# Norm steps of two token chunks placed inside the output projection of a windowed-attention kernel

**Profile.** The page is one execution under the profiler, slowest core; times in us unless marked ns, Lnnn a source line. Parts: engine busy times, 40 slices in busy tenths (PEclk is TensorE's granted clock), DMA queues, the critical chain, the costliest instruction groups (busy, mean ns, idle before and its releaser), DMA issues.

```text
span 6667.5 us, 237137 instructions
## 1 busy us (share of the span) xinstructions
PE 5779.9 (87%) x93708; PEld 3639.9 (55%) x93708; DVE 5242.0 (79%) x8749; ACT 4031.7 (60%) x6382; POOL 2282.8 (34%) x1995
## 2 busy tenths in 40 slices
PE   5888888888888888888888888888888888888887
PEld 3555555555555555555555565555555555555554
DVE  5787787787878877878778778787787787777877
ACT  3666666565666665665656656666566666665665
POOL 1233243342333433423323334233233342332333
PEclk9999999999999999999999999999999999999998
DMA  4434434434344344344443443434434434344342
GB/s 79 79 72 80 75 73 83 73 75 79 73 79 77 73 81 75 74 81 70 80 76 74 80 76 73 85 68 80 76 74 80 76 71 86 69 78 78 74 80 50
DMA packets 358573, 505.63 MB, mean 76 GB/s; under 512 B 93864, under 2 KB 270585, under 8 KB 351650
## 3 DMA queue, kind: packets, MB, share of 16 engines
q1 hardware_dynamic: 357794, 492.95, 41.0%
HBM read 133.62 MB, written 50.33 MB: 28 GB/s over the span
## 4 chain that ended last, share of the span: by engine, by line
PE 40%; issue 23%; DVE 14%; POOL 14%; ACT 8%; SPq 1%; POOLq 0%; DVEq 0%; DMA 0%; ACTq 0%
PE ps L349 18%; POOL x_lo L1110 6%; DVE arena L998 5%; PE ps L612 5%; PE ps L561 3%; PE ps L632 3%; POOL arena L1118 3%; DVE mx L975 3%; PE ps L555 2%; POOL z L1126 2%; POOL y_sb L1130 2%; DVE r L1059 2%; PE ps L597 2%; ACT lnv L767 2%; PE ps L529 2%
## 5 line engine op out<-in xcount | busy, mean ns | idle before, releaser
L975 DVE TENSOR_REDUCE mx<-ps 128x3 f32<-128x432 f32 x2048 | 1162.0, 601 | 325.2 <-PE ps L484 306.9
L1126 POOL TENSOR_TENSOR z<-y,bq 96x512 f16<-96x512 f16 x256 | 289.1, 1129 | 3165.2 <-ACT y L883 3156.0
L1118 POOL TENSOR_TENSOR arena<-arena 128x448 f16<-128x448 f32 (+1 forms) x1024 | 1220.4, 1214 | 397.8 <-ACT arena L832 396.7
L832 ACT ACTIVATE arena<-ps 128x1152 f32<-128x1152 f32 (+1 forms) x1024 | 942.4, 969 | 618.3 <-PE ps L529 606.6
L998 DVE TENSOR_TENSOR arena<-arena 128x704 f16<-128x704 f32 (+1 forms) x1024 | 1157.7, 1173 | 149.5 <-ACT arena L832 142.9
L805 ACT CAST arena<-ps 96x512 f16<-96x512 f32 (+2 forms) x1216 | 725.7, 602 | 856.7 <-PE ps L349 820.0
L954 DVE TENSOR_TENSOR arena<-ps,arena 96x512 f16<-96x512 f32 (+2 forms) x1216 | 785.9, 671 | 403.6 <-ACT arena L805 403.2
L484 PEld LDWEIGHTS ps<-k_stack,q_stack 106*64 106x64 f16 x12288 | 425.0, 112 | 935.3 <-DVE mx L975 620.2
L484 PE MATMUL ps<-k_stack,q_stack 106*64 106x144 f16 x12288 | 706.2, 239 | 56.2 <-DVE mx L975 21.9
L767 ACT ACTIVATE lnv<-ps,eps 96x512 f32<-96x512 f32 (+1 forms) x711 | 462.5, 650 | 428.1 <-PE ps L632 237.2
L555 PE MATMUL ps<-v_left,arena 128*64 128x132 f16 x6144 | 503.4, 246 | 236.1 <-POOL arena L1118 146.1
(11 more groups left out here) (117 smaller groups left out, 11612.3 us busy)
## 6 DMA issues: line engine op xcount, KB each, us to landing
q_stack<-arena SPq DMA_DIRECT2D x1920, 64.0 KB, 2.3
k_stack<-arena SPq DMA_DIRECT2D x1152, 99.0 KB, 4.2
x_in<-in_x_strips SPq DMA_DIRECT2D x390, 192.0 KB, 2.5
x_res<-in_x_queries SPq DMA_DIRECT2D x64, 768.0 KB, 5.8
y_strips<-y_sb SPq DMA_DIRECT2D x256, 192.0 KB, 2.2
q_stack<-arena SPq DMA_DIRECT2D x768, 48.0 KB
v_left<-v_tmp SPq DMA_DIRECT2D x512, 51.0 KB, 2.0
x_in<-in_x_strips SPq DMA_DIRECT2D x65, 36.0 KB, 2.9
```

Of the source, the lines that this page charges most:

```text
L832: activation(p32[q % NPS][:, cols].rearrange("p (b n) -> p b n", b=len(banks)), ps[:, banks[0]:banks[0] + len(banks), 0:H * 64], ACT.Exp). ...
L975: nc.vector.tensor_reduce(mx[g][:, 0:H * MP[g]].rearrange("p (g b h j) -> p g b h j", b=2, h=3, j=jg) [:, k // jg, half, :, k % jg], ps[:, ...
L1118: tt(p_lo[q % NPS][:, cols], p32[q % NPS][:, cols], hi[:, cols], ALU.subtract)\
```

**Old kernel.**

| | us |
|---|---|
| median of 3 runs | 6679.97 (6675.29 to 6680.07) |
| profiled execution, its own time | 6669.35 |
| span of the profile | 6667.5 |
| TensorE matmul busy | 5779.9 (87%) |
| VectorE busy | 5242.0 (79%) |
| ScalarE busy | 4031.7 (60%) |
| GpSimd busy | 2282.8 (34%) |

**Computes.**

```python
x = x + conv_attention(_ln_c(x), qkv_w, qkv_b, proj_w, proj_b, rel_height, rel_width)
# inside, last: out = einsum('oc,bchw->bohw', proj_w, out) + proj_b
t = _to_tokens(x)                          # 96 channels for each pixel

def _ln_t(v, eps=1e-5):
    m = jnp.mean(v, axis=-1, keepdims=True)
    s = jnp.var(v, axis=-1, keepdims=True)
    return (v - m) / jnp.sqrt(s + eps)

def _qlinear(x, W, b):
    y = q_acc(jnp.einsum('bsk,nk->bsn', q_mul(x), q_mul(W)))
    return q_acc(y + q_mul(b))
h = jax.nn.relu(_qlinear(_ln_t(t), W1, b1))   # 96 -> 384
t = t + _qlinear(h, W2, b2)                   # 384 -> 96
```

**Patch.** The centring, the variance, the reciprocal root and the multiply of token chunks 0 and 1 are issued inside `outp`, and `ffn` begins at step 2. `outp` transposes two groups, projects them, and then transposes and projects the other two; its third and fourth transposed groups have banks of their own. Four value chunks, where it was eight, go through four banks; the rest alternate between two. The fillers of `ffn` are spread over its four steps.

```diff
-FFN_F = (3, 1), (2, 1), (1, 2), (1, 2), (2, 2), (2, 2)
+FFN_F = (0, 0), (0, 0), (3, 1), (3, 3), (3, 3), (3, 2)
-        OT_BANK, OP_BANK = (3, 4, 3, 4), (7, 0, 1, 2)
+        OT_BANK, OP_BANK = (3, 4, 1, 2), (7, 0, 1, 2)
-        VAL_EARLY, EARLY_BANKS = 8, (*V_BANK, 0, 1)
+        VAL_EARLY, EARLY_BANKS = 4, (*V_BANK, 0, 1)
...
# TensorE: outp
-                for k in range(4):
-                    ... transposes of group k
-                    filler(i + 1, k)
-                for c in range(4):
-                    ... six matmuls of group c
-                    filler(i + 1, 4 + c)
+                outp_transpose(i, 0, with_next)
+                fill(0)
+                outp_transpose(i, 1, with_next)
+                fill(1)
+                outp_matmul(i, 0, with_next)
+                fill(2)
+                outp_matmul(i, 1, with_next)
+                fill(3)
+                outp_transpose(i, 2, with_next)
+                ffn_center(i, 0)
+                fill(4)
+                outp_transpose(i, 3, with_next)
+                ffn_center(i, 1)
+                fill(5)
+                outp_matmul(i, 2, with_next)
+                ffn_variance(i, 0)
+                fill(6)
+                outp_matmul(i, 3, with_next)
+                ffn_variance(i, 1)
+                fill(7)
...
# TensorE: ffn
-                for t in range(NQ + 2):
+                for t in range(2, NQ + 2):
                     fill(t, 0)
-                    if 0 <= t - 1 < NQ:
+                    if 3 <= t <= NQ:
                         ffn_variance(i, t - 1)
                     fill(t, 1)
+                    if t == 2:
+                        if with_next:
+                            pe.wait_ge(v_lo, nth(i + 1, VC, VAL_EARLY))
+                        ffn_center(i, t)
                     if 0 <= t - 2 < NQ:
                         ffn_hidden(i, t - 2, with_next)
-                    if t < NQ:
+                    if 2 < t < NQ:
                         ffn_center(i, t)
...
# ScalarE: outp
+                outp_high(i, 0)
+                fill(0)
+                outp_high(i, 1)
+                fill(1)
+                fill(2)
+                fill(3)
+                outp_high(i, 2)
+                ffn_square(i, 0)
+                fill(4)
+                outp_high(i, 3)
+                ffn_square(i, 1)
+                fill(5)
+                ffn_rstd(i, 0)
+                fill(6)
+                ffn_rstd(i, 1)
+                fill(7)
...
# ScalarE: ffn, steps 2 to 5
                     fill(t, 0)
+                    if 3 <= t <= NQ:
+                        ffn_rstd(i, t - 1)
                     fill(t, 1)
                     ... cast of the hidden group t - 2
                     if t < NQ:
+                        ffn_square(i, t)
...
# VectorE: outp
+                outp_low(i, 0)
+                fill(0)
+                outp_low(i, 1)
+                fill(1)
+                residual(i, 0)
+                fill(2)
+                residual(i, 1)
+                fill(3)
+                outp_low(i, 2)
+                fill(4)
+                outp_low(i, 3)
+                fill(5)
+                residual(i, 2)
+                ffn_tokens(i, 0)
+                fill(6)
+                residual(i, 3)
+                ffn_tokens(i, 1)
+                fill(7)
...
# VectorE: ffn
-                for t in range(NQ + 2):
+                for t in range(2, NQ + 2):
                     fill(t, 0)
                     if 0 <= t - 3 < NQ - 1:
                         ffn_hidden(i, t - 3)
-                    if 0 <= t - 1 < NQ:
+                    if 3 <= t <= NQ:
                         ffn_tokens(i, t - 1)
                     fill(t, 1)
```

More of the change, by code:

```diff
@@ L583, in attn, with outp_transpose @@
                         values(i, q - 1)
-            def outp(i, with_next=True):
[L586 to L590, removed]
-                for k in range(4):
[L592 to L600, removed]
+            def outp_transpose(i, k, with_next):
+                if with_next:
+                    pe.wait_ge(pj_lo, nth(i + 1, NP, chunk_in(OT_BANK[k]) + 1))
+                for j in range(4 * k, 4 * k + 4):
+                    last = nc.tensor.transpose(ps[:, OT_BANK[k], 128 * (j % 4):128 * (j % 4) + 128],
+                                               o_sb[:, 2 * j:2 * j + 2, :].rearrange("p w c -> p (w c)"),
+                                               ident[:, :])
+                last.then_inc(oT_psum, 1)
@@ new lines, in outp_matmul @@
+            def outp_matmul(i, c, with_next):
+                g, e = divmod(c, 2)
+                if e == 0:
+                    pe.wait_ge(oT_lo_done, nth(i, 4, 2 * g + 2))
+                if with_next:
+                    pe.wait_ge(pj_lo, nth(i + 1, NP, chunk_in(OP_BANK[c]) + 1))
+                n = 0
+                for ab in range(2):
+                    heads = slice(64 * ab, 64 * ab + 64)
+                    for w, o in ((wp_hi, oT_hi), (wp_lo, oT_hi), (wp_hi, oT_lo)):
+                        last = mm(ps[0:C, OP_BANK[c], :], w[:, e, ab, :], o[:, 8 * g:8 * g + 8, heads],
+                                  start=n == 0, stop=n == 5)
+                        n += 1
+                last.then_inc(op_psum, 1)
@@ L601, in outp, with fill @@
+            def outp(i, with_next=True):
+                def fill(k):
                     if with_next:
                         filler(i + 1, k)
-                for c in range(4):
[L604 to L616, removed]
-                        filler(i + 1, 4 + c)
+                pe.wait_ge(pv_out, nth(i, QUADS, QUADS))
+                outp_transpose(i, 0, with_next)
[18 more added lines that the diff above has]
+                fill(7)
@@ L638, in ffn_hidden @@
                     pe.wait_ge(f_h16, nth(i, NQ, f))
-                elif with_next:
-                    pe.wait_ge(v_lo, nth(i + 1, VC, VAL_EARLY))
                 for m in range(MC):
@@ L835, in attn, with outp_high, ffn_square, ffn_rstd @@
                         maxima(i, 1)
+            def outp_high(i, k):
+                act.wait_ge(oT_psum, nth(i, 4, k + 1))
+                copy(oT_hi[:, 4 * k:4 * k + 4, :], ps[:, OT_BANK[k], :].rearrange("p (j t) -> p j t", t=128))\
+                    .then_inc(oT_hi_done, 1)
+            def ffn_square(i, f):
+                act.wait_ge(f_xc, nth(i, NQ, f + 1))
+                if f >= 2:
+                    act.wait_ge(f_var, nth(i, NQ, f - 1))
+                activation(sq[0:C, f % 2, :], ps[0:C, F_XC[f % 2], :], ACT.Square).then_inc(f_sq, 1)
+            def ffn_rstd(i, f):
+                act.wait_ge(f_var, nth(i, NQ, f + 1))
+                if f >= 1:
+                    act.wait_ge(f_rstd, nth(i, NQ, f))
+                if f >= 2:
+                    act.wait_ge(f_t8, nth(i, NQ, f - 1))
+                ln_rstd_of(ps[0:C, F_VY, :], N, 1, f % 2, f_log, f_rstd, nth(i, NQ, f + 1))
             def outp(i, with_next=True):
[L838 to L841, removed]
+                def fill(k):
                     if with_next:
                         filler(i + 1, k)
-                if with_next:
-                    for c in range(4):
-                        filler(i + 1, 4 + c)
+                outp_high(i, 0)
[14 more added lines that the diff above has]
+                fill(7)
             def ffn(i, with_next=True):
@@ L851, in fill @@
                         filler(i + 1, k)
-                for t in range(NQ + 2):
+                for t in range(2, NQ + 2):
                     fill(t, 0)
-                    if 0 <= t - 1 < NQ:
[L856 to L862, removed]
-                    fill(t, 1)
[L864 to L869, removed]
-                    if t < NQ:
[L871 to L875, removed]
+                    if 3 <= t <= NQ:
+                        ffn_rstd(i, t - 1)
+                    fill(t, 1)
+                    f = t - 2
+                    act.wait_ge(f_h, nth(i, NQ, f + 1))
+                    if f >= 1:
+                        act.wait_ge(f_r16, nth(i, NQ, f))
+                    copy(h16[:, :, :], ps[:, F_H:F_H + MC, :]).then_inc(f_h16, 1)
+                    if t < NQ:
+                        ffn_square(i, t)
                     if 0 <= t - 3 < NQ - 1:
@@ L1026, in attn, with outp_low, residual, fill @@
                         heads_out(i, q - 1)
+            def outp_low(i, k):
+                dve.wait_ge(oT_hi_done, nth(i, 4, k + 1))
+                tt(oT_lo[:, 4 * k:4 * k + 4, :], ps[:, OT_BANK[k], :].rearrange("p (j t) -> p j t", t=128),
+                   oT_hi[:, 4 * k:4 * k + 4, :], ALU.subtract).then_inc(oT_lo_done, 1)
+            def residual(i, c):
+                dve.wait_ge(op_psum, nth(i, 4, c + 1))
+                dve.wait_ge(xres_loaded, 16 * nth(i, 1, 1))
+                g, e = c // 2, c % 2
+                nc.vector.scalar_tensor_tensor(
+                    out=res_out[:, g, e], in0=ps[0:C, OP_BANK[c], :].rearrange("p (k t) -> p k t", t=64),
```

(4 more changed lines are left out.)

**Estimate beforehand.** The prediction took full TensorE to bound the output projection and VectorE the first value chunks behind it. Its terms, 3.6 + 0.5 - 1.0 = 3.1 us slower for each of 63 strips, 195 us on 6680 us, gave 6875 us, range 6740 to 6980.

**Effect.** The edit cost 6.6% of the run time.

The changed kernel took 7119.22 us (median of four runs, 7112.05 to 7119.45), against 6677.63 us for the kernel before on the same chip: the ratio is 1.0664, with a 95% interval from 1.0651 to 1.0677. That is 441.6 us, or 7.0 us for each of the 63 strips in the loop. The prediction had the direction, but its 6875 us and its upper bound of 6980 us were both too low.

What follows compares the result with a forecast made beforehand.

Steps and rivals of the forecast that it cites:

- the norm work in a stage without free TensorE time: Output projection: TensorE, busy 14.70 of 14.70 us, takes in two centring and two variance matmuls; the stage grows about 3.6 us.
- 3.6 us of matmuls: Output projection: two pairs of centring and variance passes, about 0.9 us of TensorE per pair of passes, lengthen it 3.6 us.
- 0.5 us of waits: Output projection: last chunk's subtract stands behind the second token chunk's logarithm, exponential and multiply; 0.5 us added per strip.
- the value chunks' waits: After the projection: chunk 6 waits behind hidden cast and square, chunk 9 behind VectorE's first hidden group; about 2 us each.
- I expect this part to take about 28 us, not 25: Second value chunk to VectorE's last hidden conversion: 29 us before, loses 3.6 us, but tighter orders keep it about 28.
- the term of -1.0 us: Second value chunk to VectorE's last hidden conversion: entered in the per-strip sum as 1.0 us shorter.
- again stands behind a hidden group: Last two steps: all eleven pair maxima alternate between two banks, a maximum waiting behind a hidden group; no separate size given.
- The other side: After projection: hidden matmuls start about 5 us sooner, rest shrinks to 24 us, 0.5 us gained per strip, 6648 us; chance of faster 0.14.

**Why the prediction was right in direction and wrong in size.**

**The main cause.** The slowdown of 441 us (6677.6 to 7119.2 us) has as its largest part the place that the change gave to the pair maxima: 214 or 215 us, about half. With the ten value chunks ahead of the first hidden group, and with the projection in halves and the moved norm steps held fixed, the eleven maxima were put into the last two steps as 3, 3, 3, 2 instead of 1, 2, 2, 2, 2, 2 over three steps. That cost 214 us with four banks for the first eight value chunks (6794.3 to 7008.2 us), and 215 us with two banks from the fifth on (6889.4 to 7104.3 us). Most of it hangs on a single place: one maximum taken from there gave 168 us back. The maxima alternate between two banks, and at the second place of step 4 VectorE comes only after a hidden group and a token multiply. The third maximum there finds both banks taken. This is from the timeline of the changed kernel, all engines, weight loads left out (start, us, engine, line, operation):

```profile
3067.82 1.84 DVE L1117 TENSOR_SCALAR r<-h,bq 128x512 f16<-128x512 f16 x3
...
3068.21 0.57 PE L484 MATMUL ps<-k_stack,q_stack 106*64 106x144 f16 x12
...
3069.76 0.96 DVE L1124 CAST h<-r 128x1536 fp8e5<-128x1536 f16 x1
3070.64 0.68 DVE L1109 TENSOR_TENSOR t<-ps,rstd 96x512 fp8e5<-96x512 f32 x1
3071.24 1.11 DVE L1013 TENSOR_REDUCE mx<-ps 128x3 f32<-128x432 f32 x2
3071.89 0.57 PE L484 MATMUL ps<-k_stack,q_stack 106*64 106x144 f16 x6 [3.11 <-DVE mx L1013]
3072.39 1.46 PE L657 MATMUL ps<-t,w1q 128*128 128x512 fp8e5 x3
...
3073.89 1.44 ACT L911 CAST h<-ps 128x1536 f16<-128x1536 f32 x1 [4.21 <-PE ps L657]
```

Two maxima (12 matmuls) go out at once, the third waits 3.11 us, and the hidden matmuls behind it, which need nothing from it, start only at 3072.39; ScalarE idles 4.21 us for them. The Trainium skill, "PSUM — Partial Sum Buffer", section "Engine vs sequencer instructions", says that matmuls start and complete in program order and that the queues of ScalarE and VectorE are strict FIFO; the 3.11 us here agree. With that one maximum moved to the place before, and nothing else, the same stretch reads:

```profile
3107.90 0.57 PE L484 MATMUL ps<-k_stack,q_stack 106*64 106x144 f16 x12
3108.40 0.82 PE L657 MATMUL ps<-t,w1q 128*128 128x512 fp8e5 x3
3109.26 1.44 ACT L911 CAST h<-ps 128x1536 f16<-128x1536 f32 x1
```

The wait is gone, and the kernel took 6951.5 us, 168 us less.

The wait has a second cost, in TensorE's clock. The same three hidden matmuls (L657) take 1.46 us behind the wait and 0.82 us without it. Windows of the changed kernel, the wait and what follows it, and then of the kernel with the one maximum moved (columns as in the parts of a strip; the eighth is the granted clock):

```profile
3068.80:3071.90 3.10, 0.01 (x2) 0.01 (x2) 3.00 (x6) 0.84 (x2) 0.45 (x1) 0.94 0.34 58
3071.90:3075.00 3.10, 3.10 (x12) 1.18 (x12) 1.06 (x2) 1.11 (x1) 0.00 (x0) 0.51 0.42 78
```

```profile
3107.90:3111.00 3.10, 2.06 (x19) 0.89 (x18) 3.00 (x6) 2.65 (x3) 0.52 (x1) 1.00 0.38 68
```

TensorE did next to nothing for 3.10 us, and was then granted 0.51 of its clock, the level of 1.2 GHz, for the next 3.10 us. In the changed kernel the clock over this hidden group was below 0.75 in 62 of the 64 strips, and with the one maximum moved in none. Moving the maximum also shortened VectorE's bias-and-clip instructions, from 333.2 to 292.0 us in all. How the 168 us divide between the wait, the clock and this was not tried apart.

**The whole of it, in a ladder of edits.** 6673.7 us before (beside these runs); 6735.0 with the projection in halves (+61); 6794.3 with the norm steps of two token chunks moved into it (+59); 6889.4 with two value banks for four from the fifth chunk on (+95); 7104.3 with the maxima late (+215); 7119.2 with value chunks 4 to 9 in the next step, which is the change (+15, within what the intervals leave open). A strip thus lost 1.0, 0.9, 1.5, 3.4 and 0.2 us.

**Right in direction, and near in size partly by luck: the norm work in a stage without free TensorE time.** The prediction added 3.6 us of matmuls and 0.5 us of waits to the projection of each strip, 4.1 us. From 2.65 us ahead of the first low half to the second value chunk, the stretch grew by 4.17 us. But 1.38 us of that (19.76 to 21.14 us) came with the projection in halves alone, for which the prediction had no term, and only 2.79 us with the move. The moved work added 3.20 us to TensorE's busy time, near the 3.6 us; a part of it filled waits that the halves had opened, as TensorE's wait for the low parts of the transposes fell from 63.9 to 22.8 us in the whole kernel. Of the 0.5 us of waits, 0.21 us came: the second value chunk's wait for the last projection chunk's subtract rose from 1.07 to 1.28 us.

**Right as seen, wrong as priced: the value chunks' waits.** The prediction said that value chunks 6 and 9 would each hold TensorE for 2 us, behind the hidden cast and behind the hidden group on VectorE. The trace after shows 1.97 us and 2.01 us:

```profile
3055.18 1.44 ACT L911 CAST h<-ps 128x1536 f16<-128x1536 f32 x1 [2.43 <-PE ps L657]
3056.52 0.60 ACT L865 ACTIVATE sq<-ps 96x512 f32<-96x512 f32 x1
...
3058.13 0.22 PE L349 MATMUL ps<-wqkv_hi,x_hi 128*128 128x96 f16 x1 [1.97 <-DVE v_main L997]
...
3062.88 0.25 PE L349 MATMUL ps<-wqkv_hi,x_hi 128*32 128x96 f16 x4 [2.01 <-DVE v_main L997]
```

But with chunks 4 to 9 away from there TensorE stood nearly as long: the next variance needs the square that follows the same hidden cast. With all ten chunks put ahead of the hidden group, the waits for value chunks fell from 226 to 125 us and from 73 us to nothing ahead of a centring, 129 us of waiting for that square appeared, and the kernel gained 15 us (7104.3 us). What the value chunks did cost is the bank count, 95 us. Together that is 1.7 us a strip, where the prediction named 4 us.

**The step that failed: "I expect this part to take about 28 us, not 25", the term of -1.0 us.** The stretch from the second value chunk to the last hidden conversion took 32.88 us, against 28.97 us before: +3.9 us where the sum has -1.0. The prediction said that a maximum "again stands behind a hidden group" and gave that no time of its own; it is the largest term, 3.4 us a strip. With the one maximum moved, the wait of 3.11 us went and the kernel gained 168 us, 2.7 us a strip. With those 2.7 us in, the sum of the prediction would have been 3.6 + 0.5 - 1.0 + 2.7 = 5.8 us a strip, 7043 us. Nor do the 28 us follow from the terms that were named: 29 us less the 3.6 us that moved, plus two waits of 2 us, is 29.4 us, so +0.4 us and not -1.0 us, before any maximum is counted.

**The other side did not come.** The prediction's strongest way to a gain was that an earlier first hidden group would fill what ScalarE and VectorE idled, and shrink the rest to 24 us. The first hidden matmuls did come sooner: 3.8 us behind the second value chunk, where it was 9.1 us. In the changed kernel the rest grew all the same. With the fillers in the order of before, the rest did shrink, from 28.8 us to 26.2 us, but that only paid for most of the 2.8 us by which the projection had grown. The time given for this side, 6648 us, was also not worked out right: 29 to 24 us, less 4.1 us for the projection, is a gain of 0.9 us a strip and not 0.5 us, so about 6623 us.

**What to carry to other kernels.**

When independent small groups are woven between the steps of a chain and alternate over n banks, put no more than n of them at a place where the engine that empties the banks is late; the (n+1)th stops the in-order engine and everything behind it, and here the clock was low after the stop as well. One group too many at one place cost 168 us of 7119. A wait's total in a profile is not what its removal is worth: ask what the engine would wait for next, since here 174 us less of waiting for value chunks brought 129 us of another wait and a gain of 15 us. Moving work out of a stage with bubbles into a stage whose engine is full pays only if the emptied stage gets shorter by more than the full one grows.

**What the runs showed of the hardware.**

VectorE's three bias-and-clip instructions of a hidden group take 0.87 us in some places and 1.8 to 2.2 us in others, in the kernel before and after alike. They are slow only where GpSimd runs one of its additions: in the trace after, none of the 539 of them that no GpSimd instruction overlapped took over 0.35 us. The lines are of the changed kernel:

```profile
3059.84 0.87 DVE L1117 TENSOR_SCALAR r<-h,bq 128x512 f16<-128x512 f16 x3
...
3067.82 1.84 DVE L1117 TENSOR_SCALAR r<-h,bq 128x512 f16<-128x512 f16 x3
...
3068.09 1.16 POOL L1188 TENSOR_TENSOR y_sb<-z,x_res 96x512 f32<-96x512 f16 x1 [0.17 <-POOL z L1184]
```

The Trainium skill, "SBUF — State Buffer", section "SBUF: two separate sides", describes a port pair that VectorE and GpSimd share as an exclusive lock. The 0.97 us that the group lost beside a GpSimd instruction of 1.16 us is in line with that; no run here tried it by itself. In all, these instructions took 363.8 us before and 333.2 us after, so they are no part of the slowdown.
